# A two-pass layer kernel: both projections copied out by ScalarE with one product per group, a shorter root chain, and a new order of VectorE's work in the second pass

## The diff under test

In the first pass ScalarE copies all 64 projection columns of a half out of PSUM, so VectorE multiplies from SBUF, once per group of 8 tiles, with the product stored with the tile index innermost; TensorE waits for ScalarE's copy instead of the product. `proj` has two buffers, `prod` one. The root is evaluated as a seed and a product of two quadratics of `y*y*v` (8 operations for 9), and the shift of the norm leaves out its last addition; a constant 1 is added in ScalarE's copy of the transposed tiles. The first pass's chain goes from 16 to 14 operations per pair, the second's from 13 to 12. In the second pass operations 0 and 1 of the chain (even groups) and the last one (odd groups) run between the two gating halves, and `take_z` runs near the end of the even group instead of before the statistics of the odd one. The weight `w_z` is stored to DRAM at the start and loaded again between the passes.

```diff
-SEED_GAIN = 0.703952253
-SEED_STEP = 2.38924456
-STEP_GAIN = 0.375 * SEED_GAIN
-ROOT_UNIT = 1.0 / (ROOT_CZ * STEP_GAIN) ** 2
-UNIT = 1.0 / STEP_GAIN ** 2
+ROOT_GAIN = 0.76283453
+ROOT_A = (-2.0 * 1.68908173, 1.68908173 ** 2 + 0.69757253 ** 2)
+ROOT_B = (-2.0 * 0.35966216, 0.35966216 ** 2 + 0.97660152 ** 2)
+ROOT_UNIT = 1.0 / (ROOT_CZ * ROOT_GAIN) ** 2
+UNIT = 1.0 / ROOT_GAIN ** 2
...
-CH1 = 15
-CH2 = 13
-CH3 = 13
+CH1 = 13
+CH2 = 12
+CH3 = 12
...
+    w_z_dram = nc.dram_tensor("w_z_dram", (P, HT, CZ), F32, kind="Internal").ap()
...
-        p1 = carve(2, HT, 2 * C)
-        prod = carve(2, GT, 2 * C)
+        proj = carve(2, GT, 4 * C)
+        prod = carve(2 * C, GT)
         at_out = carve(HT, P)
         st1 = carve(2, 2 * GT, 6)
-        tmp1 = carve(5, 2 * GT)
+        tmp1 = carve(4, 2 * GT)
...
+            sp.dma_start(w_z, w_z_dram).then_inc(w_z_back, 16)
...
+            act.wait_ge(weights_ready, 1)
+            act.dma_start(w_z_dram, w_z_made).then_inc(w_z_parked, 16)
...
+                            if isinstance(m, int) and m == 0 and half == 0:
+                                act.wait_ge(w_z_parked, 16)
                             if half == 0:
                                 since(act, g_stored[v % 4], (chunk_of(r, u, 1) * (U1 // 4) + v // 4) * 16)
                                 act.sem_inc(act_gate, 1)
                             A.activation(g_out[:, v % 4, half * HT:(half + 1) * HT].rearrange("p (b t) c -> p b t c", b=2),
                                          banks[:, :, :, 4 * C:], ACT.Sigmoid).then_inc(g_ready, 1)
-                            since(act, prod_ready, 2 * (m - 1) + half + 1)
-                            A.activation(p1[:, half].rearrange("p (b t) c -> p b t c", b=2),
-                                         banks[:, :, :, 0:2 * C], ACT.Copy).then_inc(p1_ready, 1)
+                            if half == 0:
+                                since(act, prod_ready, m - 1)
+                            A.activation(proj[:, v % 2, half * HT:(half + 1) * HT].rearrange("p (b t) c -> p b t c", b=2),
+                                         banks[:, :, :, 0:4 * C], ACT.Copy).then_inc(p1_ready, 1)
                         if valid(n):
                             act.wait_ge(xt_psum, 2 * n + half + 1)
                             since(act, proj_ready, 2 * (n - 1) + half + 1)
-                            A.activation(xT1[:, half], psum[:, half, :], ACT.Copy).then_inc(xt_ready, 1)
+                            A.activation(xT1[:, half], psum[:, half, :], ACT.Copy, bias=1.0).then_inc(xt_ready, 1)
...
                     m, v = n - 2, (u - 2) % U1
                     if valid(m):
-                        act.wait_ge(prod_ready, 2 * m + 2)
+                        act.wait_ge(prod_ready, m + 1)
                         rm = chunk_of(r, u, 2)
                         act.wait_ge(at_psum, 4 * rm + 4)
                         act.sem_inc(act_gate, 1)
                         blk, g = group_at(m)
                         A.activation(ba_all[:, bass.ds(blk, 2), :, bass.ds(g * GT, GT)],
-                                     prod[:, v % 2].rearrange("p t (w c) -> p w c t", w=2), ACT.Sigmoid).then_inc(ab_ready, 1)
+                                     prod.rearrange("p (w c) t -> p w c t", w=2), ACT.Sigmoid).then_inc(ab_ready, 1)
 
             phase1(act, body1)
             act.wait_ge(ab_ready, NG)
...
-            def root_op(i, v, y, t):
+            def root_op(i, v, y, t, q):
 
                 if i == 0:
                     return V.tensor_scalar(t.bitcast(I32), v.bitcast(I32), 1, None, ALU.arith_shift_right)
...
                 if i == 2:
                     return V.tensor_tensor(t, y, y, ALU.mult)
                 if i == 3:
-                    return V.scalar_tensor_tensor(t, t, -1.0, v, ALU.mult, ALU.mult)
+                    return V.tensor_tensor(t, t, v, ALU.mult)
                 if i == 4:
-                    return V.scalar_tensor_tensor(y, t, SEED_STEP, y, ALU.add, ALU.mult)
+                    return V.scalar_tensor_tensor(q, t, ROOT_A[0], t, ALU.add, ALU.mult)
                 if i == 5:
-                    return V.tensor_tensor(t, y, y, ALU.mult)
+                    return V.scalar_tensor_tensor(t, t, ROOT_B[0], t, ALU.add, ALU.mult)
                 if i == 6:
-                    return V.scalar_tensor_tensor(t, t, SEED_GAIN ** 2, v, ALU.mult, ALU.mult)
-                if i == 7:
-                    return V.scalar_tensor_tensor(t, t, -10.0 / 3.0, t, ALU.add, ALU.mult)
-                return V.scalar_tensor_tensor(y, t, 5.0, y, ALU.add, ALU.mult)
-
-            def spread_op(i, st, tmp, eps):
+                    return V.scalar_tensor_tensor(y, q, ROOT_A[1], y, ALU.add, ALU.mult)
+                return V.scalar_tensor_tensor(y, t, ROOT_B[1], y, ALU.add, ALU.mult)
+
+            def spread_op(i, st, tmp, eps, square=0):
 
                 if i == 0:
                     return V.tensor_tensor(tmp[:, 0], st[:, :, 1], st[:, :, 4], ALU.subtract)
                 if i == 1:
                     return V.scalar_tensor_tensor(tmp[:, 1], st[:, :, 2], CZ * eps, st[:, :, 5], ALU.add, ALU.add)
                 if i == 2:
-                    return V.scalar_tensor_tensor(tmp[:, 0], tmp[:, 0], ROOT_UNIT * CZ / 4.0, tmp[:, 0], ALU.mult, ALU.mult)
-                return V.scalar_tensor_tensor(tmp[:, 1], tmp[:, 1], ROOT_UNIT, tmp[:, 0], ALU.mult, ALU.add)
-
-
-            def norm_op(i, r, u, par, base):
-
-                st, y, shift = st1[:, par], norm1[:, par, 0], norm1[:, par, 1]
-                if i < 2:
-                    spread_op(i, st, tmp1, EPS_C).then_inc(chain1, 1)
-                elif i == 2:
-                    V.tensor_tensor(tmp1[:, 2], st[:, :, 1], st[:, :, 4], ALU.add).then_inc(chain1, 1)
-                elif i < 5:
+                    return V.scalar_tensor_tensor(tmp[:, square], tmp[:, 0], ROOT_UNIT * CZ / 4.0, tmp[:, 0], ALU.mult, ALU.mult)
+                return V.scalar_tensor_tensor(tmp[:, 1], tmp[:, 1], ROOT_UNIT, tmp[:, square], ALU.mult, ALU.add)
+
+
+            def norm_op(i, par, base):
+
+                st, y, mean = st1[:, par], norm1[:, par, 0], norm1[:, par, 1]
+                if i > 1:
                     dve.wait_ge(chain1, base + i)
                     dve.sem_inc(dve_gate, 1)
-                    spread_op(i - 1, st, tmp1, EPS_C).then_inc(chain1, 1)
-                elif i < 14:
-                    dve.wait_ge(chain1, base + i)
-                    dve.sem_inc(dve_gate, 1)
-                    root_op(i - 5, tmp1[:, 1], y, tmp1[:, 3]).then_inc(chain1, 1)
-                elif i == 14:
-                    dve.wait_ge(chain1, base + i)
-                    dve.sem_inc(dve_gate, 1)
-                    V.scalar_tensor_tensor(tmp1[:, 2], tmp1[:, 2], -0.5, y, ALU.mult, ALU.mult).then_inc(chain1, 1)
+                if i < 3:
+                    spread_op(i, st, tmp1, EPS_C, 2).then_inc(chain1, 1)
+                elif i == 3:
+                    V.scalar_tensor_tensor(mean, tmp1[:, 0], 0.5, st[:, :, 4], ALU.mult, ALU.add).then_inc(chain1, 1)
+                elif i == 4:
+                    spread_op(3, st, tmp1, EPS_C, 2).then_inc(chain1, 1)
+                elif i < 13:
+                    root_op(i - 5, tmp1[:, 1], y, tmp1[:, 3], tmp1[:, 2]).then_inc(chain1, 1)
                 else:
-                    dve.wait_ge(chain1, base + i)
-                    dve.sem_inc(dve_gate, 1)
-                    V.tensor_scalar(shift, tmp1[:, 2], 1.0, None, ALU.add).then_inc(norm_ready, 1)
+                    V.scalar_tensor_tensor(mean, mean, -1.0, y, ALU.mult, ALU.mult).then_inc(norm_ready, 1)
 
             def body1(r):
                 for u in range(U1):
...
                     def chain(*ops):
                         if chains:
                             for i in ops:
-                                norm_op(i, r, u, par, base)
-
-                    def product(m, v, half):
+                                norm_op(i, par, base)
+
+                    def product(m, v):
                         if valid(m):
-                            dve.wait_ge(p1_ready, 2 * m + half + 1)
-                            since(dve, ab_ready, m - 1)
+                            dve.wait_ge(p1_ready, 2 * m + 2)
+                            since(dve, ab_ready, m)
                             dve.sem_inc(dve_gate, 1)
-                            banks = psum[:, 2 + 2 * half:4 + 2 * half, 0:2 * (4 * C + CZ)].rearrange(
-                                "p b (t c) -> p b t c", t=2)
-                            V.tensor_tensor(prod[:, v % 2, half * HT:(half + 1) * HT].rearrange("p (b t) c -> p b t c", b=2),
-                                            banks[:, :, :, 2 * C:4 * C],
-                                            p1[:, half].rearrange("p (b t) c -> p b t c", b=2), ALU.mult).then_inc(prod_ready, 1)
+                            V.tensor_tensor(prod.rearrange("p w t -> p t w"), proj[:, v % 2, :, 2 * C:4 * C],
```

(77 more changed lines are left out.)

## The program it belongs to

```python
# x: (1, 512, 512, 128); C = 16, E = 64, K = 8
xn = ln(x)                                       # over the 128 channels, eps 1e-6
a = sigmoid((xn @ Wa1 + ba1) * (xn @ Wa2 + ba2)) # 16 channels
b = sigmoid((xn @ Wb1 + bb1) * (xn @ Wb2 + bb2))
g = sigmoid(xn @ Wg + bg)                        # 128 channels
z = einsum('bikc,bkjc->bijc', a, b)              # z: 512 x 512 x 16
x = x + g * ((ln(z) * ln2_g + ln2_b) @ Wz + bz)
t = x as tokens; tn = ln(t)                      # eps 1e-5
logits = tn @ gate_w.T + gate_b                  # 64 experts
probs = softmax over all 512 * 512 tokens; top 8 tokens of each expert
out = t + scatter_add(expert MLP of the gathered tokens)
```

## The kernel as it stood

| | before |
|---|---|
| time, median of 3 (lowest to highest) | 3087.32 us (3082.12 to 3098.08) |
| the profiled execution | 3084.8 us, span 3083.1 us |
| PE busy | 2505.4 us, 81% |
| PE weight load busy | 2079.9 us, 67% |
| DVE busy | 2589.4 us, 84% |
| ACT busy | 1354.6 us, 44% |
| POOL busy | 1748.8 us, 57% |
| DMA | 248 GB/s mean |

### Profiler output for the unedited kernel

One profiled execution on the slowest core, in us unless ns is written; L12 is line 12 of the kernel. 1 busy time (PEld: TensorE's weight loads), 2 busy tenths in 40 slices (PEclk: granted clock), 3 DMA queues, 4 the chain that ended last, 5 costly groups with the idle time before them and its releaser, 6 DMA issues. The chain is left out here.

```text
span 3083.1 us, 75376 instructions
## 1 busy us (share of the span) xinstructions
PE 2505.4 (81%) x16595; PEld 2079.9 (67%) x16595; DVE 2589.4 (84%) x10539; ACT 1354.6 (44%) x3008; POOL 1748.8 (57%) x2714
## 2 busy tenths in 40 slices
PE   5888888888888886788988888888888888877726
PEld 4777777777777775576776767667767666756514
DVE  6888888888888882699999998898999999998951
ACT  3766666666666663233333333333333333333310
POOL 4766666666666663565555555555555555544420
PEclk9999999999999998899999999999999989898957
DMA  4888888878887774687887877777777767788806
GB/s 157 256 253 247 254 248 247 253 248 251 247 250 251 250 243 148 204 280 257 272 279 255 278 270 247 242 255 260 267 257 270 264 237 269 258 289 319 319 31 222
DMA packets 276120, 763.25 MB, mean 248 GB/s; under 512 B 45563, under 2 KB 78781, under 8 KB 275645
## 3 DMA queue, kind: packets, MB, share of 16 engines
q1 hardware_dynamic: 246844, 739.94, 72.3%
q10 hardware_dynamic: 28416, 19.09, 2.1%
q0 software_dynamic: 512, 0.53, 0.1%
HBM read 471.74 MB, written 287.70 MB: 246 GB/s over the span
## 5 line engine op out<-in xcount | busy, mean ns | idle before, releaser
L518 POOL TENSOR_SCALAR arena<-arena 128x128 f32<-128x128 f32 x1792 | 776.3, 449 | 391.5 <-DVE arena L825 391.5
L1309 PE MATMUL psum<-w_all,arena 128*128 128x192 f32 x4096 | 913.4, 328 | 0.1
L1306 PE MATMUL psum<-ident,arena 128*128 128x128 f32 x2048 | 566.9, 277 | 180.5 <-DVE arena L849 159.9
L584 POOL TENSOR_TENSOR arena<-arena 128x512 f32<-128x512 f32 x256 | 324.3, 1267 | 679.0 <-DVE arena L999 450.3
L1309 PEld LDWEIGHTS psum<-w_all,arena 128*128 128x128 f32 x4096 | 627.8, 194 | 36.2 <-ACT arena L660 0.4
L711 ACT ACTIVATE arena<-psum 128x1024 f32<-128x1024 f32 x256 | 261.9, 1023 | 885.6 <-PE psum L1379 876.5
L855 DVE BATCH_NORM_STATS2 arena<-arena 128x6 f32<-128x128 f32 x2048 | 532.8, 282 | 1.7
L1029 DVE BATCH_NORM_STATS2 arena<-arena 128x6 f32<-128x128 f32 x2048 | 505.2, 282 | 11.2 <-POOL arena L586 8.9
L1379 PE MATMUL psum<-w_exp,arena 128*128 128x64 f32 x4096 | 510.0, 280 | 0.0
L1379 PEld LDWEIGHTS psum<-w_exp,arena 128*128 128x128 f32 x4096 | 504.9, 201 | 0.0
L652 ACT ACTIVATE arena<-psum 128x512 f32<-128x512 f32 x512 | 305.8, 597 | 357.5 <-PE psum L1309 351.9
(11 more groups left out here) (187 smaller groups left out, 3123.2 us busy)
## 6 DMA issues: line engine op xcount, KB each, us to landing
arena<-in_x_dram SPq DMA_DIRECT2D x512, 512.0 KB, 4.5
gate_dram<-arena SPq DMA_DIRECT2D x256, 512.0 KB, 4.8
arena<-gate_dram SPq DMA_DIRECT2D x256, 512.0 KB, 5.8
out_dram<-arena SPq DMA_DIRECT2D x256, 512.0 KB, 3.1
arena<-aT_dram SPq DMA_DIRECT2D x128, 256.0 KB, 5.2
aT_dram<-arena SPq DMA_DIRECT2D x64, 256.0 KB, 3.1
b_flat<-in_L_ffn_weight_dram ACTq DMA_DIRECT2D x64, 256.0 KB, 5.5
b_flat<-in_L_ffn_weight_dram SPq DMA_DIRECT2D x32, 512.0 KB, 11.3
```

The source lines that it names most:

```text
L518: norm = G.tensor_scalar(x_in[:, s, t], x_in[:, s, t], norm1[:, par, 0, i + t:i + t + 1], norm1[:, par, 1, i + t:i + t + 1], ALU.mult, ALU ...
L584: G.tensor_tensor(yg[:, s, 0:HT], yg[:, s, 0:HT], xg[:, s, 0:HT], ALU.add)
L1306: xt = PE.transpose(psum[:, half, t * P:(t + 1) * P], x_in[:, u % NX1, half * HT + t], ident[:, :])
L1309: pr = PE.matmul(psum[:, 2 + 2 * half + t // 2, at:at + 4 * C + CZ], xT1[:, half, t * P:(t + 1) * P], w_all[:, :], start=True, stop=True)
```

## A guess before measuring

A hand-over loop was taken to bound the first pass, VectorE the second. From 3087 us, 110 us (first pass) and 30 us (second) were subtracted, giving 2947 us, range 2885 to 3040.

## Timing with the edit

Run time went down by 5.6%.

The changed kernel takes 2914.82 us (median of 4, 2911.89 to 2920.12), the kernel before 3085.85 us on the same occasion. The ratio is 0.9441, with a 95% interval of 0.9411 to 0.9471: faster by 5.6%, 171 us. The profiled execution is the slowest of the four, 2920.12 us; its span is 2918.4 us, 164.7 us less than that of the kernel before (3083.1 us).

The account below looks back on a forecast made before the run.

Parts of the forecast that it names:

- A loop of hand-overs between ScalarE, VectorE and TensorE bounds the first pass.: First pass: ScalarE copies, VectorE multiplies from PSUM, then TensorE may refill; TensorE idles 87.3 us in 600 at that product.
- 4.05 us per group, 110 us saved.: First pass: a group falls from 4.48 us to 4.05, not the full 3.80; 256 groups save about 110 us.
- VectorE keeps about 3.5 us of work per group.: First pass: VectorE's remaining work, about 3.5 us, given with DMA rising to about 0.93 as reasons against the full gain.
- The change takes VectorE out of this loop.: First pass: VectorE leaves the hand-over loop and has two fewer chain operations per pair; ScalarE has room for the longer copy.
- One serial operation per pair goes, worth 0.32 us.: Second pass, VectorE the limit at 924 busy of 1000 us: one serial operation per pair disappears, worth 0.32 us between starts.
- Another operation, with z's copy, fills gaps.: Second pass: another operation and z's copy fill gaps; no separate size, within 0.25 us per pair, about 30 us over 128.
- The first operation's 0.64 us turns into waiting.: Second pass: the chain's first operation, 0.64 us, moves ahead of GpSimd's additions; much becomes waiting, as statistics need the second addition.
- The feared other side: Chain operations between gating halves stick behind GpSimd, delaying the second half up to 0.9 us, 230 us: 3205 us; slower 0.07.

## Afterwards

### Why the prediction was right on the sum and wrong on some of its steps

The forecast was 2947 us, faster, with a range of 2885 to 3040 us, and the kernel took 2914.8 us, 171 us less than before. The main cause of the gain is the first pass: 107 of the 165 us between the two profiles. It comes from two parts that together give more than the sum of each. The new hand-over of the product (ScalarE copies both projections, TensorE waits for that copy) alone shortens the pass by 46 us, two fewer operations in the chain alone by 8 us, both by 107 us. The second pass gives 56 us. With its old order put back and only the shorter chain it gives 54 us, so its new order as a whole gives nothing, and by elimination nearly all is the one operation fewer; no run put that operation back by itself.

- **"A loop of hand-overs between ScalarE, VectorE and TensorE bounds the first pass."** Right. With only the product put back to PSUM, TensorE waited 88.0 of 600 us for it again, as the 87.3 us before, and the kernel took 3006.4 us, 92 us more, its first pass 99 us more.
- **"4.05 us per group, 110 us saved."** Right in size: 4.05 us (148 groups in 600 us) and 107 us. There is luck in it: the 4.05 us was a guess between 4.48 us and 3.80 us, and of the two reasons for not going lower, VectorE's work was taken too small, and DMA was busy 0.87, not 0.93, and is not shown to have limited anything.
- **"VectorE keeps about 3.5 us of work per group."** Wrong, and this is the step that failed in the first pass. It is busy 3.80 us per group, as before (3.82). The product out of SBUF costs 621 ns, where two of 286 ns stood, and the eighth tile's norm went from 336 to 391 ns. So VectorE, not the loop of hand-overs, sets most of the new pace, busy 562 of 600 us. Two operations on 16 columns per pair, added as links of the chain, lengthen the first pass by 61 us. Added where nothing waits for them they lengthen it by 73 us, of which about 42 us lie in pairs without a pause, 0.37 us for each of these 112 pairs; most of the rest goes with 13 pauses of VectorE, 40.2 us in all, that fit waits for code.
- **"The change takes VectorE out of this loop."** Half right. TensorE no longer waits for the product itself, but ScalarE still does, 152.4 us in 600, and TensorE waits 36.6 us behind ScalarE's copy of the transposed tiles.
- **"One serial operation per pair goes, worth 0.32 us."** Right and larger than booked. With the second pass's old order and only the shorter chain the pass fell from 1663.3 to 1609.8 us, 54 us; 128 times 0.32 us is 41 us, and the rest is within the 20 us by which equal code differed between profiles. The prediction took 0.25 us of a pair's 13 us for the second pass, 30 us in all; the pass gave 0.44 us per pair, 56 us. This is the mis-sized term of the sum.
- **"Another operation, with z's copy, fills gaps."** Wrong for the copy. It costs 37 us at the end of the even group: put back to the odd group, the kernel took 2878.0 us. The gap between two dependent operations is 0.32 us from start to start, and the copy alone takes 0.34 us of it. Above all it brings idle time that it doesn't have in the odd group. From 1600 to 2600 us VectorE waits 16.0 us before it for TensorE's product of z, in 6 cases, up to 5.3 us at a time; and most executions start late, 0.26 us on average (13.5 us in 51 cases) with no releaser. In the odd group both are zero. The lateness is seen only where the address comes from a register, and not in the odd group, where the copy stands behind a 0.69 us FIND_INDEX8; so register work that a 0.17 us operation is too short to cover is the likely reason, read from the traces and not tested by a run. With the copy in its old place, the two moves of chain operations between the gating halves are worth 40 us (second pass 1609.8 us with neither, 1567.5 us with both); which of the two earns them was not run apart in that setting. The change's order therefore comes out even: about 40 us won, 37 us given back.
- **"The first operation's 0.64 us turns into waiting."** Right, with z's copy in its new place. Moved, it takes 326 ns for 641, and the statistics wait longer for GpSimd. With the chain's first two operations put back alone the kernel took 2918.1 us, 3 us more, inside the spread.
- **The feared other side, the second gating half held back behind GpSimd by up to 0.9 us a group,** did not happen. The second half has no idle time before it in the trace, and the chain's first operation, now ahead of it, takes 326 ns.

The first operation's time fits what the Trainium skill says in "SBUF — State Buffer", section "Who interferes with whom": a VectorE instruction with two SBUF inputs contends with a GpSimd instruction that reads SBUF, and the order of issue decides which of them blocks. By that rule the trace agrees: the operation has two SBUF inputs and, from 1600 to 2600 us, took 688 ns on average in the kernel before, and 350 ns in the kernel after, where a GpSimd instruction was already running at its start (69 of 76 and 68 of 79 cases), and 174 and 176 ns where none was. The same rule has the product out of SBUF slow GpSimd's norm, and the traces fit it: a tile takes 495 ns in the kernel after (448 before) and 451 ns with the product put back to PSUM and all else kept.

What stays open: how much of the 61 us by which the first pass grew with its chain back at 16 operations comes from the norm being ready later, and why the second pass of equal code lasted 1587 us behind two slower first passes and 1607 us behind the fast one. The traces give a likely reason for the second. The instruction queue q14 moved 113 packets in that pass of the kernel after (1607.4 us), 112 with two operations added in the first pass that nothing waits for (1597.9 us), 104 with the product put back to PSUM (1587.8 us) and 103 with the first pass's chain back at 16 operations (1587.3 us); VectorE's pauses of over 1.5 us with no releaser add up to 24.5, 22.7, 15.6 and 14.6 us. The granted clock from 1600 to 2600 us was 0.95, 0.96, 0.97 and 0.97. No run changed only where the code lies, so this is not shown. The runs whose second pass was compared above, its old order wholly put back and z's copy put back, moved 113 and 114 packets in it, as the kernel after.

### What to carry to other kernels

Where two limits lie close together, price a change with both gone: the hand-over alone gave 46 us, the shorter chain alone 8 us, together 107 us of the first pass, and undoing each from the finished kernel cost it 99 and 61 us. Before work is moved into a "gap" between dependent operations, compare its own start-to-start time with the gap, and check whether its input is ready there: here the copy met waits for TensorE of up to 5.3 us that it did not have in its old place. A test that adds instructions may add waits for code with them; the trace has to say what the added time is made of. A long order change should be split by part: here one part won about 40 us and another gave 37 us back, which the total doesn't show.

### What the runs showed of the hardware

- VectorE idled with no releaser before the copy of z, whose address is computed in registers, 13.5 us in 51 cases, 0.26 us each, when it stood behind a 0.17 us operation, and not at all when it stood behind FIND_INDEX8 (0.69 us); with a fixed address (13 executions) this idle time is missing. Its register instructions on VectorE's queue took 80 to 105 ns each. That they are the reason was not tested.
- In the second pass dependent operations on 16 columns with nothing between them start 0.32 us apart, although one lasts 0.17 us. With one statistics instruction between them the same two starts are 0.32 us apart as well, so there the operation adds about 0.12 us: eight statistics in a row took 1.63 us, 0.20 us each.
- A product of 256 columns with two SBUF inputs and a strided output took 621 ns while GpSimd was normalizing, two products of 128 columns with one input in PSUM 286 ns each.
- With two more instructions per pair in the first pass, VectorE stood still once in 13 of 16 loops of eight pairs, 2.5 to 4.0 us at a time, and each pause ended 1.84 to 1.93 us after a packet of the instruction queue started. Each was followed, 0.5 to 3.9 us later, by 3.4 or 6.8 us in which TensorE's granted clock was 0.5 (1.2 GHz); the same pass of the kernel after has 3.4 us at that level in all.
